# Two 16-head attentions: q and k rotated and split into bf16 parts in PSUM, rotated columns from TensorE, biases by a product

### Which function is being tuned?

```python
def _rope(x, positions):                      # causal attention, L2_attn
    x1 = x[..., 0::2]
    x2 = x[..., 1::2]
    r1 = x1 * cos - x2 * sin
    r2 = x1 * sin + x2 * cos
    return jnp.stack([r1, r2], axis=-1).reshape(x.shape)
qkv = jnp.einsum('bsd,ed->bse', x, W_qkv)
...
q = _rope(q, positions)
k = _rope(k, positions)
scores = jnp.einsum('bhqd,bhkd->bhqk', q, k) / jnp.sqrt(jnp.float32(dk))
scores = jnp.where(causal[None, None, :, :], scores, -jnp.inf)
attn = jax.nn.softmax(scores, axis=-1)
out = jnp.einsum('bhqk,bhkd->bhqd', attn, v)
...
q = (x @ Wq + bq).reshape(bsz, seq, H, HD).transpose(0, 2, 1, 3)   # L2_ffn
k = (x @ Wk + bk).reshape(bsz, seq, H, HD).transpose(0, 2, 1, 3)
v = (x @ Wv + bv).reshape(bsz, seq, H, HD).transpose(0, 2, 1, 3)
q = q * cos + _rotate_half(q) * sin           # rotate_half: [-x2, x1]
k = k * cos + _rotate_half(k) * sin
scores = jnp.einsum("bhqd,bhkd->bhqk", q, k) / sqrt(HD)
attn = jax.nn.softmax(scores, axis=-1)
ao = jnp.einsum("bhqk,bhkd->bhqd", attn, v)
attn_out = ao.transpose(0, 2, 1, 3).reshape(bsz, seq, d) @ Wo + bo
x1 = _layernorm(x + attn_out, g1, be1)
```

### Which lines change?

TensorE now projects 512 columns per tile of tokens: q, k, and q and k with the halves of each head swapped; v follows in a bank of its own. For the first attention the columns are also reordered so that both attentions rotate by halves. VectorE multiplies the two groups by tables of cosine and signed sine (which now carry the scale of q) and adds them, with the sum left in PSUM; two tiles go together. ScalarE casts the first two bf16 parts straight from PSUM and copies them to the other slots, VectorE subtracts in PSUM and writes the third part. The biases of q and k enter as a bf16 product of 96 rows in three parts; the bias of v goes once, at the start, through the output weights into the output bias, which GpSimd adds. Nominal times: the heads start at 20 instead of 26, a scan step is 3.4 instead of 3.6, the norm's square root on GpSimd is ordered 1.0 earlier. In the diff, lines "..." also stand for removed lines of the old function, printed above.

```diff
+    bqk_b = sbt(top, "bqk_b", [96, 4 * D], BF16)
...
         def gpsimd(pool):
-            yield at + 2.2
+            yield at + 1.2
             pool.wait_ge(shifted, 1)
...
-    def rope_parts(st, tag, ready, w_qkv, bias, half, tiles4, banks, spare, at, again):
...
+    def rope_parts(st, tag, ready, w_qkv, bias, tiles3, banks, vbank, at, again):
+        vals, parts, tmp = tiles3
+        pj, vj, vcp, mixed, summed, off, cast, split, spread, blank = (st.sem(f"{tag}_{n}") for n in (
+            "pj", "vj", "vcp", "mixed", "summed", "off", "cast", "parts_split", "spread", "blank"))
+        first = PS.index(banks[0])
+        OWN, REST = (0, 4), (5, 2)
+        COPIES = ((0, 0, (1, 2)), (1, 0, (3, 5)), (0, 1, (3,)), (1, 1, (1,)))
+        f = "p (j i e) -> p j i e"
+        cos, sin = (W(n).rearrange(f, j=NJ, e=HD) for n in ("cos", "sin"))
+        heads = "p (i h e) -> p i h e"
+        def slot(i, w):
+            return parts[:, :, i, :, w * HD:(w + 1) * HD]
+        def half(a, lo=0, hi=2 * D):
+            return BANKS[:, first + 2 * a:first + 2 * a + 2, lo:hi]
+        def half_slot(a, w):
+            return parts[:, 2 * a:2 * a + 2, :, :, w * HD:(w + 1) * HD].rearrange("p j i h e -> p j (i h) e")
         def gpsimd(pool):
             if again:
                 yield at
                 pool.wait_ge(ready, 2)
...
+                nc.gpsimd.memset(parts[:, :, 0, :, SK:SM], 0.0).then_inc(blank, 1)
             else:
                 yield at - 5.0
                 nc.gpsimd.memset(vals[:, :, :, HD + 1:], 0.0)
                 nc.gpsimd.memset(vals[:, :, :, HD], 1.0)
...
+                nc.gpsimd.memset(parts[:, :, 0, :, SK:], 0.0)
+                nc.gpsimd.memset(parts[:, :, 1, :, SK:SM], 1.0)
+                nc.gpsimd.memset(parts[:, :, 1, :, SM:], 0.0).then_inc(blank, 1)
         def tensor(pe):
...
             for j in range(NJ):
...
+                yield at + 0.95 * j
+                if j == 0:
+                    pe.wait_ge(ready, 2)
+                if bias is not None:
+                    nc.tensor.matmul(banks[j], bc(WBF("ones3", 96), [96, P]), bias[:, :], start=True, stop=False)
+                nc.tensor.matmul(banks[j], XT[:, j * P:(j + 1) * P], w_qkv[:, 0:4 * D], start=(bias is None), stop=True).then_inc(pj, 1)
+            yield at + 3.7
+            for j in range(NJ):
+                last = nc.tensor.matmul(vbank[:, j * P:(j + 1) * P], XT[:, j * P:(j + 1) * P], w_qkv[:, 4 * D:], start=True, stop=True)
+            last.then_inc(vj, 1)
+            yield at + 5.4
+            pe.wait_ge(vcp, 1)
+            idle_products(vbank, 7)
+            yield at + 7.2
+            pe.wait_ge(off, 2)
+            idle_products(vbank, 7)
+            yield at + 9.0
+            pe.wait_ge(split, 2)
+            idle_products(vbank, 7)
         def scalar(act):
...
+            def take(a, lvl):
+                nc.scalar.copy(half_slot(a, OWN[lvl]), half(a).rearrange("p j (i h e) -> p j (i h) e", i=2, e=HD)).then_inc(cast, 1)
+            def copies(i, lvl, places):
+                for w in places:
+                    nc.scalar.copy(slot(i, w), slot(i, OWN[lvl])).then_inc(spread, 1)
+            yield at + 3.6
+            act.wait_ge(summed, 1)
+            take(0, 0)
+            yield at + 4.8
+            act.wait_ge(vj, 1)
+            nc.scalar.copy(vals[:, :, :, 0:HD], vbank.rearrange("p (j h v) -> p j h v", j=NJ, v=HD)).then_inc(vcp, 1)
+            yield at + 5.6
+            act.wait_ge(summed, 2)
+            take(1, 0)
+            yield at + 6.3
+            act.wait_ge(off, 1)
+            take(0, 1)
+            act.wait_ge(cast, 3)
+            copies(*COPIES[0])
+            yield at + 7.7
+            act.wait_ge(off, 2)
+            take(1, 1)
+            act.wait_ge(cast, 4)
+            copies(*COPIES[1])
+            yield at + 9.4
+            copies(*COPIES[2])
+            copies(*COPIES[3])
         def vector(dve):
             V = nc.vector
...
+            for a in range(2):
+                for j in (2 * a, 2 * a + 1):
+                    yield at + 1.3 + 0.95 * j
+                    dve.wait_ge(pj, j + 1)
+                    for table, source, dest in ((cos, banks[j][:, 0:2 * D], tmp[:, j, :]), (sin, banks[j][:, 2 * D:], banks[j][:, 2 * D:])):
+                        ins = V.tensor_tensor(dest.rearrange(heads, i=2, e=HD), source.rearrange(heads, i=2, e=HD),
+                                              bc(table[:, j, :, :].unsqueeze(2), [P, 2, H, HD]), ALU.mult)
+                    ins.then_inc(mixed, 1)
+                yield at + 3.3 + 1.9 * a
+                dve.wait_ge(mixed, 2 * a + 2)
+                V.tensor_tensor(half(a), tmp[:, 2 * a:2 * a + 2, :], half(a, 2 * D, 4 * D), ALU.add).then_inc(summed, 1)
+            for a in range(2):
+                yield at + 5.9 + 1.2 * a
+                dve.wait_ge(cast, a + 1)
+                whole = half(a).rearrange("p j (i h e) -> p j (i h) e", i=2, e=HD)
+                V.tensor_tensor(whole, whole, half_slot(a, OWN[0]), ALU.subtract).then_inc(off, 1)
+            for a in range(2):
+                yield at + 8.0 + 1.0 * a
+                dve.wait_ge(cast, a + 3)
+                for i in range(2):
+                    js = slice(2 * a, 2 * a + 2)
+                    V.tensor_tensor(slot(i, REST[i])[:, js], half(a, i * D, (i + 1) * D).rearrange("p j (h e) -> p j h e", e=HD),
+                                    slot(i, OWN[1])[:, js], ALU.subtract).then_inc(split, 1)
         pieces = Pieces()
         pieces.tensor, pieces.scalar, pieces.gpsimd, pieces.vector = tensor, scalar, gpsimd, vector
...
+        pieces.cast, pieces.split, pieces.spread, pieces.blank, pieces.vcp = cast, split, spread, blank, vcp
         return pieces
...
             yield at - 3.0
-            pe.wait_ge(rope.whole, rope.copies)
-            pe.wait_ge(rope.blank, rope.blanks)
-            pe.wait_ge(rope.vcp, NJ)
+            pe.wait_ge(rope.cast, 4)
+            pe.wait_ge(rope.split, 4)
+            pe.wait_ge(rope.spread, 6)
+            pe.wait_ge(rope.blank, 1)
+            pe.wait_ge(rope.vcp, 1)
             turn(0)
             turn(1)
...
         def gpsimd(pool):
-            return
-            yield
+            if bias is not None:
+                yield at - 24.0
+                nc.gpsimd.tensor_tensor(add_to[:, :, :], add_to[:, :, :], bc(bias.unsqueeze(1), [P, NJ, D]), ALU.add).then_inc(biased, 1)
         def vector(dve):
-            link = Chain(dve, ch)
+            yield at + 2.8
             if bias is not None:
-                yield at
-                link(nc.vector.tensor_tensor(add_to[:, :, :], add_to[:, :, :], bc(bias.unsqueeze(1), [P, NJ, D]), ALU.add))
-            yield at + 2.8
+                dve.wait_ge(biased, 1)
             dve.wait_ge(dn, 1)
             nc.vector.tensor_tensor(add_to[:, :, :], add_to[:, :, :], banks[1].rearrange(tiles, j=NJ), ALU.add).then_inc(added, 1)
...
         SMALL = (stats, mv, rstd)
+        HEADS_AT = 20.0
         vals = st.sb("vals", [P, NJ, H, VW])
-        parts = [st.sb(f"parts_{n}", [P, NJ * H, HS], BF16) for n in "qk"]
+        parts = st.sb("parts", [P, NJ, 2, H, HS], BF16)
         short = ExitStack()
-        qkv = st.sb("qkv", [P, NJ, 2 * D], scope=short)
-        rot = st.sb("rot", [P, NJ, 2 * D], scope=short)
-        tmp = st.sb("tmp", [P, 2, NJ, D], scope=short)
+        tmp = st.sb("tmp", [P, NJ, 2 * D], scope=short)
         short.close()
         turned = [st.sb(f"parts_{n}T", [P, H // 2, SEQ], BF16) for n in "qk"]
         qm = st.sb("qm", [P, 2, 2, SEQ], BF16)
...
         layers, before = [], None
-        for tag, w_qkv, bias, half, causal, w_o, add_to, bias_o in (
-                ("a2", W("qkv2"), None, False, True, W("o2"), X, None),
-                ("a3", W("qkv3"), W("bqkv3"), True, False, W("o3"), XN, W("bo3"))):
+        for tag, w_qkv, bias, causal, w_o, add_to, bias_o in (
+                ("a2", W("qkv2"), None, True, W("o2"), X, None),
+                ("a3", W("qkv3"), bqk_b, False, W("o3"), XN, W("bo3"))):
             ln = norm_parts(st, f"{tag}_ln", X, XN, SMALL, at, dst_t=XT, banks=(RING[1], RING[0]), after=before,
                             spare=WEIGH, idle=10)
-            rope = rope_parts(st, tag, ln.ready, w_qkv, bias, half, raw, RING, WEIGH, at + 6.0, bool(layers))
-            head = head8_parts(st, tag, rope, heads, causal, O, RING, WEIGH, at + 26.0, u)
+            rope = rope_parts(st, tag, ln.ready, w_qkv, bias, raw, RING, WEIGH, at + 6.0, bool(layers))
+            head = head8_parts(st, tag, rope, heads, causal, O, RING, WEIGH, at + HEADS_AT, u)
             back = back_parts(st, f"{tag}_pb", head, O, ot[:, 0, :], w_o, add_to, RING, head.end + 0.5, bias=bias_o)
             layers += [ln, rope, head, back]
             at, before = head.end + 4.5, (back.added, 1)
         OH = st.sb("OH", [32, 1024])
         TB = st.sb("TB", [32, H])
         LN = st.sb("LN", [H, 1024])
...
+            @block.tensor
```

(71 more changed lines are left out.)

### What did one profiled run look like?

How to read it: one execution, slowest core, us unless ns; L and a number is a source line. 1 busy time by engine, 2 the same in 40 slices (tenths; PEclk the granted TensorE clock), 3 DMA queues, 4 the chain that set the end, 5 groups by cost and what they waited for, 6 DMA issues and landing times. The chain is left out here.

```text
span 5645.7 us, 70330 instructions
## 1 busy us (share of the span) xinstructions
PE 4758.2 (84%) x22340; PEld 2223.0 (39%) x22340; DVE 3632.7 (64%) x8308; ACT 2719.9 (48%) x5086; POOL 1504.1 (27%) x1900
## 2 busy tenths in 40 slices
PE   4688887988879888898888988889887988889888
PEld 2244244432444324443244432444334543344344
DVE  5766855677556785657755677655865668556545
ACT  2255553644536454364542654435554455436443
POOL 2612620136200451106401064010630116201100
PEclk8899998998989999999899998999988999989889
DMA  4411310123101231012200132001320113201000
GB/s 134 134 40 57 107 63 2 47 67 100 53 3 53 73 100 40 3 53 94 86 33 16 40 111 82 20 23 48 107 75 16 35 46 107 74 5 53 1 27 6
DMA packets 150414, 315.66 MB, mean 56 GB/s; under 512 B 16192, under 2 KB 24896, under 8 KB 150000
## 3 DMA queue, kind: packets, MB, share of 16 engines
q1 hardware_dynamic: 150016, 310.82, 17.3%
HBM read 307.55 MB, written 3.21 MB: 55 GB/s over the span
## 5 line engine op out<-in xcount | busy, mean ns | idle before, releaser
L195 PE MATMUL BANKS<-WB 128*128 128x512 bf16 x2080 | 580.7, 431 | 252.0 <-DVE heads_parts_q L1327 65.4
L757 POOL TENSOR_TENSOR heads_work<-heads_work,heads_c_all 128x512 f32<-128x512 f32 x384 | 493.0, 1286 | 468.7 <-DVE heads_work L791 463.5
L1497 ACT ACTIVATE heads_prob<-BANKS 128x512 f32<-128x512 f32 (+3 forms) x768 | 376.7, 517 | 254.8 <-PE BANKS L1394 248.8
L211 POOL TENSOR_TENSOR rstd<-rstd,WF 128x4 f32<-128x4 f32 x24 | 24.2, 1006 | 1663.0 <-DVE rstd L229 1663.0
L724 PE MATMUL BANKS<-heads_work,WF 128*128 128x512 f32 x768 | 444.0, 663 | 7.0 <-DVE m_du L767 7.0
L195 PEld LDWEIGHTS BANKS<-WB 128*128 128x128 bf16 x2080 | 216.0, 108 | 586.6 <-issue 253.2
L1538 DVE TENSOR_REDUCE heads_nmax<-BANKS 128x1 f32<-128x512 f32 x384 | 248.7, 681 | 66.4 <-PE BANKS L1394 65.8
L404 POOL TENSOR_TENSOR rstd<-rstd,WF 128x4 f32<-128x4 f32 x48 | 48.5, 1010 | 908.6 <-DVE rstd L425 908.6
L2145 DVE CUSTOM_DVE_ANT_0 attn_biased<-BANKS,attn_toep 128x512 f32<-128x512 f32 x384 | 262.8, 684 | 34.1 <-DMA attn_toep<-bias_line 21.0
L2124 ACT COPY attn_probt<-BANKS 128x512 f32<-128x512 f32 x384 | 223.5, 582 | 126.6 <-PE BANKS L2050 124.1
L2116 ACT ACTIVATE attn_prob<-attn_biased,attn_nmax 128x512 f32<-128x512 f32 x384 | 280.3, 730 | 1.1 <-DVE attn_nmax L2145 1.0
(11 more groups left out here) (919 smaller groups left out, 10554.0 us busy)
## 6 DMA issues: line engine op xcount, KB each, us to landing
heads_c_all<-bc_rows SPq DMA_DIRECT2D x384, 256.0 KB, 3.2
heads_b_all<-bc_rows SPq DMA_DIRECT2D x192, 256.0 KB, 3.6
attn_toep<-bias_line SPq DMA_DIRECT2D x96, 448.0 KB, 4.4
last_x_w<-in_w SPq DMA_DIRECT2D x48, 512.0 KB, 3.5
s_c_all<-bc_rows SPq DMA_DIRECT2D x64, 256.0 KB, 3.3
yheads_c_all<-bc_rows SPq DMA_DIRECT2D x64, 256.0 KB, 3.2
s_b_all<-bc_rows SPq DMA_DIRECT2D x32, 256.0 KB, 3.7
yheads_b_all<-bc_rows SPq DMA_DIRECT2D x32, 256.0 KB, 3.6
```

The costliest lines, as they stand in the source:

```text
L195: nc.tensor.matmul(bank, ident_b, bc(ident_b[:, 0:1], [P, SEQ]), start=True, stop=True)
L757: nc.gpsimd.tensor_tensor(work[:, m % RW, :], work[:, m % RW, :], c_all[:, m % RC, :], ALU.mult).then_inc(rd, 1)
L1497: nc.scalar.activation(prob[:, i % PR, lo:hi], bank("T", i)[:, lo:hi], ACT.Exp).then_inc(exped, 1)
```

### What were the times without the change?

| | before |
|---|---|
| median of 3 runs | 5668.21 us (5660.7 to 5670.02) |
| profiled execution | 5647.6 us, span 5645.7 us |
| granted clock of TensorE, mean | 0.927 |
| PE busy | 4758.2 us (84%) |
| DVE busy | 3632.7 us (64%) |
| ACT busy | 2719.9 us (48%) |
| POOL busy | 1504.1 us (27%) |

### What did the forecast say?

The chain of each attention's preparation, no single engine, was taken to bound the kernel. About 119 us gained less 32 us given back left some 87 us, with some 5 us once at the start: 5583 us, range 5535 to 5635 us.

### Did it help?

Run time went down by 2.2%.

The changed kernel takes 5546.85 us (median of four, 5540.75 to 5549.54) against 5669.11 us of the kernel before on the same chip: a ratio of 0.9782, with a 95% interval of 0.9769 to 0.9796. It is 122 us faster; 85 us were forecast.

A forecast was written before the change was run, and what follows sets the result against it.

The forecast's parts named there:

- the chain of each preparation: Projections to first transposes or score reduction: claimed to bound the kernel there, at 27.8 us (first attention) and 29.5 us (second).
- VectorE's work: In each preparation: without most casts and bias additions, about 7.0 us should stay instead of some 13 us.
- the gain of each preparation: Each preparation was to gain some 8.5 us, 17 us in each of seven sequences with a scan, about 119 us.
- The sum: Forecast length of a new preparation: 14 us alone, about 19.5 us with the scan's operations and the same wait.
- the old wait of 5.39 us: VectorE's wait in the preparation behind a scan product that TensorE reaches late; the forecast kept it.
- TensorE's time: Projections in the preparation: 5.49 us for 384 columns was to become 7.3 us, plus 1.8 us for v.
- What is given back: Some 1.5 pairs of scan steps move into the score stretches, at 4.6 us a sequence, 32 us in all.
- The other side: Score stretches: fewer idle products lower TensorE's clock, costing 104 us, to 5687 us; chance of slower by over 0.2%: 0.05.
- The last sequence: The sequence without a scan: claimed to add little to the gain, with no separate size given.

### Why was the prediction right in its direction and too low in the gain?

- **The cause.** It was said that the chain of each preparation (from the projections to the first score product) bounds the kernel there, with VectorE in its middle, and that the new rotation shortens it. That was right, and it is the main cause of the measured 122 us: with the new rotation alone, in the old order of the streams, the kernel took 0.9729 of the time before, and with the new order alone (heads at 20, scan step at 3.4, old rotation) 1.0056. The two preparations of a sequence went from 30.7 and 29.7 us to 17.9 and 19.6 us.
- **VectorE's work.** It was forecast to fall from some 13 us to 7.0 us in each preparation. VectorE's busy time in the rotation was 12.5 and 16.6 us before and is 6.9 and 7.1 us after, 15.1 us less in the two together, not 12. The new size was right; the second attention was counted as the first. More than half of the 15.1 us was no work of its own: in the last sequence, where no scan runs on GpSimd, the same old operations kept VectorE busy only 9.6 and 11.3 us, so by this comparison some 8 us was time in which GpSimd slowed them. Casts are the part that was priced by a run: with them on VectorE again the kernel took 5565.5 us, 0.6% above the full change.
- **The step that failed: the gain of each preparation, put at 8.5 us.** It measured 12.8 and 10.2 us. The sum gave 19.5 us from the start of the projections to the first transposes, and kept in it the old wait of 5.39 us behind the scan's broadcast product; in the second sequence this stretch took 14.8 us, and that wait is gone. The sum was also loose in itself: its terms of 7.3 and 1.8 us for TensorE and about 6 us for what follows make 15.1 us where it said 14, and the wait fills the rest, so that the scan's own operations, named in it, had no time. Where the gain lies: in the first preparation VectorE is busy 7.3 us less and idle 5.5 us less; in the second it is busy 10.7 us less and idle 0.6 us more. So the wait that the sum kept explains the miss in the first, and the greater work of the second attention the miss there. In these figures is one scan step fewer in each preparation (5, not 6).
- **Why the wait went.** In the first attention of the second sequence, VectorE's first product came 8.2 us after the projections began, behind that wait; it now comes 1.8 us after, tile by tile. With the products made to wait for all four projections the kernel took 5584.9 us, and the preparations grew by 2.9 and 4.3 us. But the wait also held 1.8 us of eight idle products that TensorE took before the broadcast, and a preparation now has 21 idle products, not 50. No run changed these alone, so how much of the first preparation's gain is theirs is open.
- **TensorE's time.** The row of 5.49 us for 384 columns was scaled by columns to 7.3 us, without asking at what clock it ran. In the second sequence it had run at 0.50 of full speed throughout, while in the second attention the same columns took 2.7 us at 1.00. In the changed kernel the first attention's projections and v, forecast at 9.1 us, took 6.2 to 7.6 us in the seven sequences, at mean clocks of 0.60 to 0.73, as the clock rose to full at different points in them. The Trainium skill, "TensorE: Matmul & The Clock Gate", says that a gate passes a share of the clock's pulses, set by how busy TensorE has been; the two spacings of the loads, 0.85 and 0.43 us, agree with two levels.
- **What is given back.** 4.6 us a sequence were forecast, from scan steps that move into the scores where VectorE is busy. It measured 5.4 us: 2.3 us in the first scores, 0.7 us in the second, and 2.5 us after them. The size was nearly right by luck, since the place was missed. The first scores hold 18 scan steps before and after, and the steps that left the preparations went to the stretch between the attentions and to the second scores, one each. At the same granted clock of 1.00 the first scores took 60.6 us against 59.3 us before; the rest of their 2.3 us came with a lower clock. The stretch after the second scores holds 5 scan steps before and after, with VectorE busy only 12.3 of 30.5 us; which wait grew there isn't shown. The denser scan step brings the loss: with that put back alone, the kernel took 0.9736 of the time before, better than the full change at 0.9782.
- **The other side.** It was feared that TensorE, with fewer idle products, gets a lower clock in all score stretches, by a tenth, up to 5687 us. On average this didn't come: 0.98 and 0.88 in the first and second scores before, 0.95 and 0.92 after. But in three of seven sequences the first scores fell to 0.90 to 0.92 and took 63.7 to 65.2 us, against 60.6 to 61.5 us in the others. That fewer idle products did it isn't shown: with the casts on VectorE, and as few idle products, the clock was 1.00 in all seven.
- **The last sequence.** It has no scan beside it. Its preparations went from 17.6 to 15.0 us and from 18.1 to 13.8 us, and VectorE was busy 2.6 and 4.3 us less in them, which is all of it: the preparation follows VectorE's work there too. Yet its whole heads stage gained 0.5 us, since the clock in its first scores fell from 0.74 to 0.60, and these grew from 45.9 to 49.7 us (the stretch between the attentions by 2.5 us more). With the casts on VectorE that clock was 0.74 and the stage took 180.2 us, against 186.1 us in the full change and 186.6 us before. So here nearly the whole gain went with the lower clock; why it fell in one kernel and not in the other is open.

### What carries over to other kernels?

Where two streams share in-order engines, price an operation by what its place in the order makes the others wait for: making the products wait for all tiles, and not read each from PSUM as it arrives, lengthened the preparations by 2.9 and 4.3 us. Move casts to an engine that idles when the busy one bounds the chain. And measure a rearranged order apart from the code that it came with: here the new order took back some 30 us of the 150 us that the new rotation gives in the old one. Read the granted clock of every sequence, the last one too: here stretches that the change doesn't touch paid for the one that it shortens.

### What did the runs show of the hardware?

VectorE and GpSimd slow each other on some SBUF operations, and the waiting one is recorded as long rather than idle. From the timeline of the kernel before, first attention, VectorE and then GpSimd:

```profile
1208.23 0.67 DVE L1313 TENSOR_TENSOR heads_tmp<-heads_qkv,WF 128x512 f32<-128x512 f32 x1
1208.93 1.63 DVE L1314 TENSOR_TENSOR heads_rot<-heads_tmp 128x512 f32<-128x512 f32 x1
...
1208.39 1.63 POOL L757 TENSOR_TENSOR heads_work<-heads_work,heads_c_all 128x512 f32<-128x512 f32 x1 [7.27 <-DVE heads_work L791]
1213.68 1.71 POOL L753 TENSOR_TENSOR heads_work<-heads_b_all,m_du 128x512 f32<-128x512 f32 x1
```

An addition of 0.69 us takes 1.63 us when a GpSimd product runs beside it, and GpSimd's own products take 1.63 and 1.71 us, where their median is 1.27 us in both kernels. Operations of VectorE with one input in PSUM were not slowed in these runs: of 256 drive products before none took over 0.733 us, and in the changed kernel the subtractions in PSUM have a maximum of 0.700 us. The Trainium skill, "SBUF — State Buffer", section "Who interferes with whom", states this as an exclusive lock between a VectorE instruction with two SBUF inputs and a GpSimd instruction that reads SBUF; these rows agree.

There is a price for it: a VectorE cast of 128x512 from fp32 to bf16 took 0.69 us out of PSUM (with the casts on VectorE) and 0.40 us out of SBUF when undisturbed (kernel before). The Trainium skill, "VectorE: DVE Perf Modes", section "Why PSUM operands drop a tier", says that a PSUM operand of fp32 is read at the plain rate; the two casts agree. ScalarE took 0.59 us for the cast out of PSUM.
